# The last feed-forward block of a twelve-phase model as one unrolled program across its four groups

**Profiler page.** How to read it: one execution, slowest core, us unless ns; L and a number is a source line. 1 busy time by engine, 2 the same in 40 slices (tenths; PEclk the granted TensorE clock), 3 DMA queues, 4 the chain that set the end, 5 groups by cost and what they waited for, 6 DMA issues and landing times. The chain is left out here.

```text
span 5606.4 us, 89182 instructions
## 1 busy us (share of the span) xinstructions
PE 4671.9 (83%) x31415; PEld 2825.6 (50%) x31416; DVE 3940.2 (70%) x7641; ACT 2951.1 (53%) x5022; POOL 2671.8 (48%) x2468
## 2 busy tenths in 40 slices
PE   7769999999999999777855887887896689966577
PEld 5546666666666666424632343443563354424344
DVE  4349888888888888576456999999653336547355
ACT  3326777777777777463334656565453225533221
POOL 7437667766776677342074666666332201001100
PEclk7789999999999999887867999999998769977788
DMA  1000000000000000000000000000000000020000
GB/s 22 16 25 1 1 21 5 1 21 1 21 1 22 1 4 3 1 0 3 12 0 14 1 1 0 1 1 1 15 1 0 13 6 18 1 69 5 15 6 7
DMA packets 76503, 50.26 MB, mean 9 GB/s; under 512 B 27879, under 2 KB 71159, under 8 KB 75319
## 3 DMA queue, kind: packets, MB, share of 16 engines
q1 hardware_dynamic: 74039, 43.77, 3.0%
q0 software_dynamic: 2048, 1.05, 0.1%
HBM read 40.18 MB, written 1.18 MB: 7 GB/s over the span
## 5 line engine op out<-in xcount | busy, mean ns | idle before, releaser
L4158 POOL TENSOR_TENSOR l_attn_read<-l_attn_state,l_attn_c_rows 128x1024 f32<-128x1024 f32 x256 | 604.5, 2362 | 292.3 <-DVE l_attn_state L4060 173.6
L2959 POOL TENSOR_TENSOR l_ffn_t<-l_ffn_t 128x512 f32<-128x512 f32 x384 | 488.4, 1272 | 515.9 <-DVE l_ffn_t L2826 515.9
L2560 PE MATMUL psum<-l_ffn_wq,l_ffn_xsT 128*128 128x512 f32 x1152 | 566.2, 600 | 12.3 <-DVE l_ffn_t L2826 10.8
L3780 PE MATMUL psum<-l_attn_read,ident 128*128 128x512 f32 x1024 | 491.6, 598 | 7.3 <-DVE l_attn_yz L4068 5.0
L2970 POOL TENSOR_TENSOR l_ffn_p<-l_ffn_p,l_ffn_sm 128x512 f32<-128x512 f32 x384 | 399.2, 1040 | 64.1 <-DVE l_ffn_sm L2858 47.7
L2965 POOL TENSOR_TENSOR l_ffn_t<-l_ffn_t,l_ffn_ss 128x512 f32<-128x512 f32 x384 | 400.4, 1043 | 0.7 <-DVE l_ffn_ss L2841 0.7
L2724 ACT COPY l_ffn_pT<-psum 128x512 f32<-128x512 f32 x384 | 224.3, 584 | 219.9 <-PE psum L2590 216.5
L2822 DVE TENSOR_TENSOR l_ffn_t<-psum,l_ffn_tab 128x512 f32<-128x512 f32 x384 | 263.4, 686 | 106.5 <-ACT l_ffn_sq L2707 104.7
L4060 DVE TENSOR_TENSOR_SCAN l_attn_state<-l_attn_decay,psum 128x1024 f32<-128x1024 f32 x144 | 329.0, 2285 | 4.5
L2718 ACT ACTIVATE l_ffn_p<-l_ffn_p 128x512 f32<-128x512 f32 x384 | 241.3, 628 | 149.6 <-DVE l_ffn_p L2849 147.4
L3936 ACT ACTIVATE l_attn_decay<-l_attn_dt,l_attn_a 128x1016 f32<-128x1016 f32 x256 | 292.9, 1144 | 36.8 <-DVE l_attn_state L4057 33.4
(11 more groups left out here) (905 smaller groups left out, 11848.6 us busy)
## 6 DMA issues: line engine op xcount, KB each, us to landing
l_ffn_wq<-in_L_ffn_Wqkv SPq DMA_DIRECT2D x6, 1536.0 KB, 6.5
l_xattn_toep<-s4d_taps SPq DMA_DIRECT2D x4, 2048.0 KB, 17.4
l_ffn_wo<-in_L_ffn_Wo SPq DMA_DIRECT2D x6, 512.0 KB, 7.7
l_ffn_w<-in_L_ffn_W SPq DMA_DIRECT2D x6, 341.0 KB
l_ffn_w<-in_L_ffn_w SPq DMA_DIRECT2D x3, 512.0 KB, 4.0
x_all<-in_x SPq DMA_DIRECT2D x4, 256.0 KB, 4.7
l_attn_k<-l_attn_dense_k POOLq DMA_DIRECT2D x64, 16.0 KB, 1.8
l_attn_q<-l_attn_dense_q SPq DMA_DIRECT2D x64, 16.0 KB
```

The costliest lines, as they stand in the source:

```text
L2560: nc.tensor.matmul(ring[it % 2], xsT[:, n % 2, m % G, :], wq[:, z, i * 512:(i + 1) * 512], start=True, stop=True).then_inc(itemed, 1)
L2959: nc.gpsimd.tensor_tensor(t1[:, m % G, i, :], t1[:, m % G, i, :], t2[:, x % 3, :], ALU.add).then_inc(added, 1)
L3780: last = nc.tensor.matmul(total[:, h * GT:(h + 1) * GT], K.ident[:], read[:, k % 3, h * GT:(h + 1) * GT], start=(n == 0), stop=(n == N - 1 ...
L4158: nc.gpsimd.tensor_tensor(read[:, k % 3, :].rearrange("p (h n) -> p h n", h=2), state[:, k % 3, :].rearrange("p (h n) -> p h n", h=2), row ...
```

**Old kernel.**

| what | us |
|---|---|
| median of 3 runs (lowest, highest) | 5613.59 (5609.98, 5622.70) |
| span of the profiled execution | 5606.4 |
| its TensorE, VectorE, ScalarE, GpSimd busy | 4671.9, 3940.2, 2951.1, 2671.8 |
| weight loads of the phase issued (w_up, w_down, shared down), from the span's start | 5319.38, 5320.63, 5322.35 |
| first transposes of the phase | 5331.07 |
| last product of TensorE starts | 5591.37 |
| layer norm of the last group: statistics, aggregation | 1.28, 0.38 |
| the same: 1/sqrt on GpSimd, two steps | 0.23, 1.04 |
| the same: four scalings on VectorE | 1.11 |
| GpSimd scaling of one 128 x 128 tile (phase before, L4577) | 0.372 |
| store of the result issued, landed after | 5600.55, 5.1 |

**Reference program.**

```python
def _L3_ffn_ref(x, gate_w, expert_bias, w_gate, w_up, w_down, shared_gate_w, shared_up_w, shared_down_w):
    scores = jax.nn.sigmoid(jnp.einsum('bsd,ed->bse', x, gate_w))
    _, inds = jax.lax.top_k(scores + expert_bias, 8)
    selected = jnp.take_along_axis(scores, inds, axis=-1)
    selected = selected / selected.sum(axis=-1, keepdims=True) * 2.826
    combine = jnp.einsum('bske,bsk->bse', jax.nn.one_hot(inds, 16), selected)
    h = jax.nn.silu(jnp.einsum('bsd,eid->bsei', x, w_gate)) * jnp.einsum('bsd,eid->bsei', x, w_up)
    ye = jnp.einsum('bsei,edi->bsed', h, w_down)
    y = jnp.einsum('bsed,bse->bsd', ye, combine)
    g = jnp.einsum('bsd,id->bsi', x, shared_gate_w)
    u = jnp.einsum('bsd,id->bsi', x, shared_up_w)
    return y + jnp.einsum('bsi,di->bsd', jax.nn.silu(g) * u, shared_down_w)
...
x = _layernorm(x + _L3_ffn_ref(x, ...), axis=-1)
```

**Patch.** The loop is gone, and the four groups are written out as one program without borders. Each group is 17 units, the shared network and the 16 experts, and the pipeline of two units ahead runs on from the last unit of a group into the first of the next. x of the next group is transposed at unit 5, its logits are made at unit 7, and its routing runs on VectorE in five parts at units 8 to 12, with two buffers for xT, scores and total. The residual is added where the shared unit's product is read. Statistics run on VectorE behind a group's last unit, and GpSimd makes 1/sqrt and scales the rows; each group's rows are then stored by a transfer of their own. The weights load under the first group's transposes and routing, each waited for where it is first used.

```diff
-        load(K, *[(w[i][:], I[pre + n].rearrange("e a b -> a e b")) for i, n in ((1, "w_up"), (2, "w_down"))], (sd[:], I[pre + "shared_down_w"]))
-        with nc.Fori(0, NB // G) as i:
-            load_group(K, b0)
-            with stage(nc, "logits", "tanhed", "dve_step", "shared", "silued", "z_ready", "shared_out") as (
...
-            with stage(nc, "g_dot", "u_dot", "silued", "product", "y_dot", "added") as (block, g_dot, u_dot, silued, product, y_dot, added):
...
-            finish_group(K, b0, f=total[:])
+        sc, ch, rp = sb("sc", [128, 2, G, E]), sb("ch", [128, G, E]), sb("rp", [128, G, E])
+        hT, pr, xT = (sb(n, [128, 2, GT]) for n in ("hT", "pr", "xT2"))
+        total = sb("total", [128, 2, G, D])
+        st, mv, rs = sb("st", [128, G, 6]), sb("mv", [128, G, 2]), sb("rs", [128, G])
+        HG, HU, Y, MISC, LOGIT = K.bank[0:2], K.bank[2:4], K.bank[4:6], K.bank[6], K.bank[7]
+
+        group = lambda n: n // PER
+        shared = lambda n: n % PER == 0
+        expert = lambda n: n % PER - 1
+        adds_to = lambda n: sum(1 if shared(m) else G for m in range(n + 1))
+
+        names = ("up_in", "down_in", "x_turned", "x_moved", "logits", "tanhed", "route_step", "g_dot", "u_dot", "silued", "product", "y_dot", "added",
+                 "stats_step", "var_ready", "rstd_step", "rstd_ready", "normed", "written")
+        with stage(nc, *names) as (block, up_in, down_in, x_turned, x_moved, logits, tanhed, route_step, g_dot, u_dot, silued, product, y_dot, added,
+                                   stats_step, var_ready, rstd_step, rstd_ready, normed, written):
+            @block.sync
+            def _(sp):
+                sp.dma_start(sd[:], I[pre + "shared_down_w"]).then_inc(down_in, 16)
+                sp.dma_start(w[1][:], I[pre + "w_up"].rearrange("e a b -> a e b")).then_inc(up_in, 16)
+                sp.dma_start(w[2][:], I[pre + "w_down"].rearrange("e a b -> a e b")).then_inc(down_in, 16)
+                for g in range(NG):
+                    sp.wait_ge(normed, G * (g + 1))
+                    sp.dma_start(K.out[g * G:(g + 1) * G].rearrange("b t d -> t b d"), K.x_all[:, g * G:(g + 1) * G, :]).then_inc(written, 16)
+                sp.wait_ge(written, 16 * NG)
+
+            @block.tensor
+            def _(pe):
+                def turn_x(g):
+                    if g:
+                        pe.wait_ge(x_moved, g)
+                    for i in range(G):
+                        last = nc.tensor.transpose(MISC[:, i * T:(i + 1) * T], K.x_all[:, g * G + i, :], K.ident[:])
+                    last.then_inc(x_turned, 1)
+
+                def route(g):
+                    pe.wait_ge(x_moved, g + 1)
+                    if g:
+                        pe.wait_ge(tanhed, g)
+                    for i in range(G):
+                        last = nc.tensor.matmul(LOGIT[:, i * E:(i + 1) * E], xT[:, g % 2, i * T:(i + 1) * T], gate[:], start=True, stop=True)
+
+                def first(n):
+                    g = group(n)
+                    if n >= 2:
+                        pe.wait_ge(silued, n - 1)
+                        pe.wait_ge(product, n - 1)
+                    if shared(n):
+                        pe.wait_ge(x_moved, g + 1)
+                    if n == 1:
+                        pe.wait_ge(up_in, 16)
+                    by_g, by_u = (sg[:], su[:]) if shared(n) else (w[0][:, expert(n), :], w[1][:, expert(n), :])
+                    nc.tensor.matmul(HG[n % 2], by_g, xT[:, g % 2, :], start=True, stop=True).then_inc(g_dot, 1)
+                    nc.tensor.matmul(HU[n % 2], by_u, xT[:, g % 2, :], start=True, stop=True).then_inc(u_dot, 1)
+
+                def second(n):
+                    pe.wait_ge(product, n + 1)
+                    if n >= 2:
+                        pe.wait_ge(added, adds_to(n - 2))
+                    if n == 0:
+                        pe.wait_ge(down_in, 32)
+                    by_y = sd[:] if shared(n) else w[2][:, expert(n), :]
+                    for i in range(G):
+                        last = nc.tensor.matmul(Y[n % 2][:, i * D:(i + 1) * D], pr[:, n % 2, i * T:(i + 1) * T], by_y, start=True, stop=True)
+                    last.then_inc(y_dot, 1)
+
+                turn_x(0)
+                route(0)
+                for s in range(NU + 2):
+                    if s < NU:
+                        first(s)
+                    if s >= 2:
+                        second(s - 2)
+                    if s < NU and s % PER == 5 and group(s) + 1 < NG:
+                        turn_x(group(s) + 1)
+                    if s < NU and s % PER == 7 and group(s) + 1 < NG:
+                        route(group(s) + 1)
+
+            @block.scalar
+            def _(act):
+                def move_x(g):
+                    act.wait_ge(x_turned, g + 1)
+                    if g >= 2:
+                        act.wait_ge(u_dot, PER * (g - 1))
+                    nc.scalar.copy(xT[:, g % 2, :], MISC).then_inc(x_moved, 1)
+
+                def tanh(g):
+                    act.wait_ge(logits, g + 1)
+                    if g >= 2:
+                        act.wait_ge(added, adds_to(PER * (g - 1) - 1))
+                    nc.scalar.activation(sc[:, g % 2, :, :].rearrange("p g e -> p (g e)"), LOGIT[:, 0:G * E], ACT.Tanh, scale=0.5).then_inc(tanhed, 1)
+
+                def silu(n):
+                    act.wait_ge(g_dot, n + 1)
+                    if n >= 2:
+                        act.wait_ge(product, n - 1)
+                    nc.scalar.activation(hT[:, n % 2, :], HG[n % 2], ACT.Silu).then_inc(silued, 1)
+
+                move_x(0)
+                tanh(0)
+                for s in range(NU):
+                    silu(s)
+                    if s % PER == 5 and group(s) + 1 < NG:
+                        move_x(group(s) + 1)
+                    if s % PER == 7 and group(s) + 1 < NG:
+                        tanh(group(s) + 1)
+
+            @block.vector
+            def _(dve):
+                route_op = Chain(dve, route_step)
+                step = Chain(dve, stats_step)
+
+                def route(g, part):
+                    s_ = sc[:, g % 2, :, :]
+                    if part == 0:
+                        dve.wait_ge(tanhed, g + 1)
+                        route_op(nc.vector.tensor_scalar(s_, s_, 0.5, 0.5, ALU.mult, ALU.add))
+                        route_op(nc.vector.tensor_tensor(ch[:], s_, rows(bias[:], G), ALU.add))
+                    if part in (1, 2):
+                        for i in (2 * part - 2, 2 * part - 1):
+                            route_op(nc.vector.max(m8[:, i, :], ch[:, i, :]))
+                            route_op(nc.vector.match_replace(rp[:, i, :], m8[:, i, :], ch[:, i, :], NEG))
+                    if part == 3:
+                        route_op(nc.vector.tensor_tensor(ch[:], ch[:], rp[:], ALU.not_equal))
+                        route_op(nc.vector.tensor_tensor(s_, s_, ch[:], ALU.mult))
+                        route_op(nc.vector.reduce_sum(sm[:], s_, AX))
+                    if part == 4:
+                        route_op(nc.vector.reciprocal(sm[:], sm[:]))
+                        route_op(nc.vector.tensor_scalar(sm[:], sm[:], ROUTE, None, ALU.mult))
+                        route_op(nc.vector.tensor_tensor(s_, s_, col(sm[:], E), ALU.mult))
+
+                def multiply(n):
+                    dve.wait_ge(silued, n + 1)
+                    dve.wait_ge(u_dot, n + 1)
+                    if n >= 2:
+                        dve.wait_ge(y_dot, n - 1)
+                    nc.vector.tensor_tensor(pr[:, n % 2, :], HU[n % 2], hT[:, n % 2, :], ALU.mult).then_inc(product, 1)
+
+                def add(n):
+                    g, z = group(n), group(n) % 2
+                    dve.wait_ge(y_dot, n + 1)
+                    if shared(n):
+                        if g >= 2:
+                            dve.wait_ge(normed, G * (g - 1))
+                        nc.vector.tensor_tensor(total[:, z, :, :], Y[n % 2].rearrange("p (g d) -> p g d", g=G), K.x_all[:, g * G:(g + 1) * G, :],
+                                                ALU.add).then_inc(added, 1)
+                    else:
+                        dve.wait_ge(added, adds_to(n - 1))
+                        for i in range(G):
+                            nc.vector.scalar_tensor_tensor(out=total[:, z, i, :], in0=Y[n % 2][:, i * D:(i + 1) * D],
+                                                           scalar=sc[:, z, i, expert(n):expert(n) + 1], in1=total[:, z, i, :],
+                                                           op0=ALU.mult, op1=ALU.add).then_inc(added, 1)
+
+                def moments(g):
+                    dve.wait_ge(added, adds_to(PER * (g + 1) - 1))
+                    for i in range(G):
+                        step(nc.vector.bn_stats(st[:, i, :], total[:, g % 2, i, :]))
+                    if g:
+                        dve.wait_ge(normed, G * g)
+                    for i in range(G):
```

(49 more changed lines are left out.)

**Estimate beforehand.** Bound by TensorE inside groups, by nothing that computes between them. From 5329: 177.5, minus 5, plus 4.5, 3 and 3 gives 5512; with the tail, an end near 5522 instead of 5606.4. Predicted 5529 us, range 5519 to 5546.

**Effect.** New time over old: 0.9849, so faster.

The changed kernel takes 5528.44 us (median of 4 runs, 5524.06 to 5530.78) against 5612.26 us (4 runs, 5609.98 to 5622.70), a ratio of 0.9849 with a 95% interval of 0.9835 to 0.9863: it is faster by 83.8 us. The profiled execution spans 5522.3 us.

What follows compares the result with a forecast made beforehand.

Steps and rivals of the forecast that it cites:

- A group's period falls from 68 us to 17 units of 2.61 us: Last phase, per group: 17 units of one pipeline, 44.4 us, plus about 1.5 us of transposes and logits at full clock.
- Routing, statistics and two table loads fit into slack: Group borders: routing (about 5 us of VectorE), moments and two ScalarE table loads cost nothing; about 1 us per group for misfits.
- The load hides transposes, routing and three units' first halves: Start of the phase: this work runs under the w_down load, taking about 5 us out of the 68 units.
- 3 us more for a clock that starts at 1.2 GHz: First units of the phase: TensorE's clock at 1.2 GHz adds 3 us to the sum.
- A tail of 10.4 us: After the last product: adds 1.2, moments 1.7, rstd 1.5, four GpSimd norms about 1.5, quarter-sized store about 4.5 us.
- The strongest way to slower: Expert units: unbroken load holds TensorE at 1.2 GHz, a unit takes 5.1 us, kernel about 5,700 us; slower overall 0.02.
- the 5329 that the sum began with: Start of the phase: w_down, issued at 5320.63, lands 8.4 us later, at 5329; the units are summed from there.

**Why the prediction was right.**

The kernel became faster because TensorE no longer stops between groups. In the phase that was changed it idled 74.2 us and now idles 13.4; and because it hardly idles, the same 864 matmuls take 186.8 us instead of 212.9, at a mean granted clock of 0.96 instead of 0.81. What removed the stops is that the next group's transposes, logits and routing run under the experts of this one, and that no stage has to open or close in between. The phase shrank from 287.0 to 200.2 us. Runs that put one part back at a time divide these 86.8 us:

| part | us | shown by |
|---|---|---|
| work of the next group overlapped with the last units of this one | 40.5 | the changed kernel with the serial order put back, no barriers: phase 240.75 |
| stages merged, barriers and clears gone, in four groups and the tail | 31.6 | the rest, see below |
| weights load under the first group's work | 10.4 | the changed kernel with the load waited for ahead of its first transposes: phase 210.6 |
| loop written out | 4.3 | the kernel before with its loop alone written out: phase 282.7 |

The second row is worked out: from the written-out loop at 282.7 us to the barrier-free serial order at 240.75 are 42.0, and 10.4 of them are the load. No run measured it alone, and it also holds the unlike ends of the two kernels behind the last group. In the written-out loop TensorE waits 11.1 us in all for stages to open, which is part of it. The first row is somewhat too large for the overlap alone: in the serial order TensorE waits for four scalings that take 3.15 us on GpSimd and took 1.11 on VectorE in the kernel before. Three borders make about 6 us, an estimate from these rows.

The steps of the forecast, one by one:

- *A group's period falls from 68 us to 17 units of 2.61 us and 1.5 us of transposes and logits, 45.9 in all.* Right: 45.70 us, with 0.44 us for the transposes and 0.89 for the logits, and TensorE busy 45.00 of 45.00 us across the border. The three periods before were 66.9 to 68.2 us, so 68 was at the upper end.
- *Routing, statistics and two table loads fit into slack, with 1 us per group that doesn't, 3 in all.* The slack was right and the 3 us were not: TensorE waited for none of it. Routing took 3.8 us of VectorE where about 5 had been put. The statistics made one product on VectorE 0.76 us late, and the pipeline of two units took it up. Of table loads one is left in the whole phase: with nothing but the loop of the kernel before written out, its eight had already become one.
- *The load hides transposes, routing and three units' first halves, 5 us of the units.* Right: w_down landed at about 5332.5, and TensorE came to the second half of the first unit at 5332.87 without a pause. The fit was close, for the three first halves ended 0.4 us behind the landing.
- *3 us more for a clock that starts at 1.2 GHz.* This term was counted twice, since the sum began at the landing of w_down. The slow stretch ran under the load, from 5322.1 to 5329. At full clock TensorE would have stood waiting for w_down instead, so the slow clock cost at most about the 0.4 us just named.
- *A tail of 10.4 us.* Measured 11.6, from the end of the last product at 5510.7 to 5522.3. The statistics and 1/sqrt were as in the kernel before. The four scalings on GpSimd took 3.13 us instead of 1.5: 0.78 us each, where I had used 0.37 from another phase. That one multiplies by one per-token number and a constant; this one subtracts one per-token number and multiplies by another. From the issue of the store to the end passed 4.0 us, where 4.5 had been allowed.
- *The strongest way to slower, a clock held at 1.2 GHz under unbroken load.* It did not come: 1.00 from one border to the next.

So the forecast of 5529 us against a measured 5528.4 is closer than its terms were, and that is luck: its errors cancelled. The two terms of 3 us for misfits and the cold clock were both too much, 6 us in all. Against them stood a base that came 3.9 us later than the 5329 that the sum began with (2.7 of them because the phase itself began later, behind code that had not changed), 1.1 us in which the last product waited for adds, and a tail 1.2 us longer than forecast. What the forecast had right is the mechanism and its size: the groups' periods and the overlap of the load.

The forecast said that TensorE idle between groups was the cost. It named the steps that fill a border and gave none of them a share. The runs do. A period fell by 21.6 us, and 13.5 of these are overlap across the border. With only the pipeline drained at each border, and everything else still made ahead, 3.5 us of them came back: 2.4 are two waits for the last adds, and at one of three borders the clock fell as well. The other 10.0 are the wait for the norm, then transposes, logits and routing in series.

The clock was a smaller part of that than the 0.60 around a border of the kernel before suggests. In the serial order TensorE was busy 198.9 us instead of 186.8, 4.0 per border. In two more runs TensorE was kept busy through the serial border by products whose result nobody reads. Only 1.7 us per border came back in either, also in the one that stayed at full clock throughout. What the full clock shortened were the transposes and logits. Behind them the next group's routing on VectorE (3.8 us) set when the pipeline could start. The Trainium skill says of this (TensorE: Matmul & The Clock Gate, section "Loop structure matters more than you think") that the loop nest decides whether matmuls stay warm. The trace agrees in the clock, which went from 0.60 to 1.00 around a border, and the filled borders show that the clock alone was not the gain.

**What to carry to other kernels.**

Where a steady loop keeps one engine busy and a border between passes does not, take the border's length from the start of one pass to the next, subtract the passes' own units, and ask which steps of the border need the last result: here none of the next group's did, so all of them could go under the units of this one. Charge the extra work of the other engines against their slack per unit, not against the sum; here a pipeline of two units swallowed 1.7 us of statistics. Don't add a cold-clock term where the cold stretch lies under a load that lands no sooner anyway, and take the price of an instruction from a row with the same operations and operands, not only the same shape. An engine chosen for its slack can lengthen the tail, where there is no slack: the four scalings of the last group take 3.13 us on GpSimd and took 1.11 on VectorE.

**What the runs showed of the hardware.**

- The clock fell in one of three alike places. With the pipeline drained at each border, TensorE waited 1.11 and 1.33 us around 1.13 us of work each time; the clock stayed at 2.4 GHz at the first and third border, and fell to 1.2 at the second for about 3 us (1.73 and 1.91 us for two products that take 1.10 and 1.02 otherwise). With eight extra products in a serial border and gaps of 0.78 and 0.68 us behind them it fell at two borders of three.
- The code before the phase, the same in all kernels, ended at quite different times: the phase's first load was issued at 5317.7, 5319.4, 5321.7, 5322.1, 5322.9, 5323.3, 5331.0 and 5335.2 us in eight profiled executions. The run with only the loop written out took 282.7 us in the phase, less than the kernel before, and yet its profiled span was longer (5613.7 against 5606.4 us). A change of a few microseconds is better read from the phase than from the kernel's time.
- GpSimd's time for a 128x128 tile with one tensor input and two scalars depends on more than the shape. It is 0.37 us for two multiplies with one per-token scalar and a constant, 0.45 for a multiply and an add with two per-token scalars (in earlier phases of the kernel before), and 0.78 for a subtract and a multiply with two per-token scalars. So a second per-token scalar does not explain the 0.78. The last two also differ in their operations and in where their scalars lie, and no run separates the two. VectorE takes 0.34 us for the last form. The rows, from the kernel before and the changed one:

```profile
L1579 POOL TENSOR_SCALAR x_all<-y,l_xattn_rs,l_xattn_nb x16: 446/448/449, 287.7 to 374.1; 128x128 f32<-128x128 f32 x16
...
L4870 POOL TENSOR_SCALAR x_all<-l_ffn_total,l_ffn_mv,l_ffn_rs x16: 783/792/804, 5382.2 to 5517.5; 128x128 f32<-128x128 f32 x16
```
